# A four-block attention pipeline: bucket tiles of four heads, stacked by transfers, and a changed order of steps

**Profiler page.** The page is one execution under the profiler, slowest core; times in us unless marked ns, Lnnn a source line. Parts: engine busy times, 40 slices in busy tenths (PEclk is TensorE's granted clock), DMA queues, the critical chain, the costliest instruction groups (busy, mean ns, idle before and its releaser), DMA issues. The chain is left out here.

```text
span 2836.9 us, 64292 instructions
## 1 busy us (share of the span) xinstructions
PE 2414.7 (85%) x18180; PEld 1323.1 (47%) x18199; DVE 2232.0 (79%) x6591; ACT 2286.8 (81%) x4255; POOL 711.7 (25%) x565
## 2 busy tenths in 40 slices
PE   2888888888888337746699999999999999999997
PEld 1555555555555226614344444444444444444443
DVE  3788888788888576785488888888888888888887
ACT  1888888888888353317699999999999999999997
POOL 2334534544444101124311111111111111111114
PEclk7899999999999659977799999999999999999999
DMA  2000000000000100000011111211111121111113
GB/s 78 13 22 12 11 17 16 11 13 20 11 11 12 44 0 1 0 30 0 16 45 53 52 45 45 60 45 45 52 52 45 45 60 45 45 53 51 45 45 89
DMA packets 182540, 96.04 MB, mean 34 GB/s; under 512 B 22539, under 2 KB 179291, under 8 KB 182491
## 3 DMA queue, kind: packets, MB, share of 16 engines
q1 hardware_dynamic: 182491, 95.45, 12.0%
HBM read 78.10 MB, written 4.73 MB: 29 GB/s over the span
## 5 line engine op out<-in xcount | busy, mean ns | idle before, releaser
L1955 DVE TENSOR_TENSOR c_Hl<-c_HF,c_Hh 128x512 f16<-128x512 f32 x1028 | 679.6, 688 | 160.9 <-ACT c_Hh L1842 144.7
L1838 ACT ACTIVATE c_HF<-c_H,c_b 128x512 f32<-128x512 f32 x1028 | 711.0, 692 | 64.2 <-PE c_H L1777 44.3
L1842 ACT ACTIVATE c_Hh<-c_H,c_b 128x512 f16<-128x512 f32 x1028 | 706.4, 687 | 0.0
L1893 POOL TENSOR_TENSOR c_EX<-c_euler,c_D 128x16 f32<-128x16 f32 x65 | 188.6, 2902 | 1194.6 <-DVE c_D L1928 1194.6
L1775 PE MATMUL c_H<-c_Ch,SH 128*128 128x512 f16 x1028 | 390.1, 379 | 0.0
L1777 PE MATMUL c_H<-c_Ch,SH 128*128 128x512 f16 x1028 | 390.0, 379 | 0.0
L1776 PE MATMUL c_H<-c_Cl,SH 128*128 128x512 f16 x1028 | 390.0, 379 | 0.0
L1786 PE MATMUL c_Y<-c_Hh,SH 128*128 128x512 f16 x1024 | 388.1, 379 | 0.3 <-DVE c_Hl L1955 0.3
L1788 PE MATMUL c_Y<-c_Hl,SH 128*128 128x512 f16 x1024 | 388.1, 379 | 0.0
L1787 PE MATMUL c_Y<-c_Hh,SH 128*128 128x512 f16 x1024 | 388.1, 379 | 0.0
L692 DVE CUSTOM_DVE_ANT_0 a_T<-a_S,a_POS 128x128 f32<-128x128 f32 x1024 | 234.8, 285 | 48.0 <-PE a_S L436 41.0
(11 more groups left out here) (300 smaller groups left out, 4372.8 us busy)
## 6 DMA issues: line engine op xcount, KB each, us to landing
c_CWB<-c_rows SPq DMA_DIRECT2D x260, 256.0 KB, 4.1
a_QN<-a_QH SPq DMA_DIRECT2D x128, 32.0 KB, 1.9
a_KN<-a_KH SPq DMA_DIRECT2D x128, 32.0 KB, 1.8
out<-d_O SPq DMA_DIRECT2D x16, 256.0 KB, 2.3
a_QN<-a_QL SPq DMA_DIRECT2D x64, 32.0 KB, 1.9
a_KN<-a_KL SPq DMA_DIRECT2D x64, 32.0 KB, 1.8
CUR<-in_ctx SPq DMA_DIRECT2D x1, 1848.0 KB
c_rows<-c_CWR SPq DMA_DIRECT2D x65, 8.0 KB, 1.4
```

What stands on the lines that cost most here:

```text
L1838: act.activation(HF[:, k % 4, :], bH[k % 4][:, :], ACT.Gelu_apprx_tanh, bias=b1[:, g % EXPERTS, f:f + 1], scale=1.0 / WSCALE).then_inc(hf_ ...
L1842: act.activation(Hh[:, g % 2, f, :], bH[k % 4][:, :], ACT.Gelu_apprx_tanh, bias=b1[:, g % EXPERTS, f:f + 1], scale=1.0 / WSCALE).then_inc( ...
L1955: dve.tensor_tensor(Hl[:, g % 2, f, :], HF[:, k % 4, :], Hh[:, g % 2, f, :], ALU.subtract)\
```

**Timings so far.**

| what | before |
|---|---|
| median time of three runs | 2843.77 us |
| time of the profiled execution | 2838.59 us |
| its span in the trace | 2836.9 us |
| busy, whole span: TensorE / VectorE / ScalarE / GpSimd | 85% / 79% / 81% / 25% |
| blocks of attention | 16 |
| one block in the steady stretch (GpSimd's copy of X to XB starts at 516.46 us and at 571.14 us) | 54.68 us |

**Computes.**

```python
q, k, v = (split_heads(h @ W + b) for W, b in ((Wq, bq), (Wk, bk), (Wv, bv)))
scores = einsum('bhqd,bhkd->bhqk', q, k) / scale
pos_k = (rel_embeddings @ Wk + bk).reshape(64, nH, d)
c2p = take_along_axis(einsum('bhqd,hpd->bhqp', q, pos_k), c2p_pos)   # 64 buckets of distance
p2c = take_along_axis(einsum('bhkd,hpd->bhkp', k, pos_k), p2c_pos)
probs = softmax(scores + (c2p + swap(p2c)) / scale)
out = einsum('bhqk,bhkd->bhqd', probs, v) @ Wo + bo + hidden_states
out = layer_norm(out) * ln_scale + ln_bias        # then layer_norm(x + out)
```

**Patch.**

- A bucket tile now holds four heads, so there are 8 per block, one a step in steps 5 to 12 (before: 16, two a step in steps 6 to 13). ScalarE writes the high part and VectorE the rest to a staging buffer ST, over the same 128x512 shape each; 16 transfers of 32 partitions per block then stack ST into AB, whose order is now kind, pair, position.
- Waits for stacked queries and keys are per group of heads.
- The key projection moves from step 1 to 2, the value projections from step 2 to steps 10 to 13, one each; the splits move behind the exponentials and a step later on VectorE. The last norm step moves from step 9 to 14 and becomes a scalar_tensor_tensor.
- The weights V of the weighted sum have 16 columns per head, not 32.
- Four matmuls whose result is not used are added at the end of a block.
- The first eight sequences of x are loaded ahead of the rest, the engines wait for the early loads only, and some fills come later.

```diff
-TILES = 4 * NG
+TILES = 2 * NG
-NORM_STEPS = (2, 3, 4, 5, 6, 7, 9)
+NORM_STEPS = (2, 3, 4, 5, 6, 7, 14)
+TILE_STEPS = (5, 6, 7, 8, 9, 10, 11, 12)
+V_STEPS = (10, 11, 12, 13)
-EARLY_MAX = range(6, 14)
-VCOLS = 32
+EARLY_MAX = range(5, 13)
+VCOLS, TILE = 16, 32
...
-        HM = sb("HM", [P, 2, TOK], F16)
-        AB = sb("AB", [P, S, 2, NG, 2, NB], F16)
+        ST = sb("ST", [P, 2, 2, S, NG, NB], F16)
+        AB = sb("AB", [P, 2, 2, S, NG * NB], F16)
...
+            def stack_rows(i, nxt, kind):
+                hold(sp, spare_sp, ab_ok.sem, ab_ok.at(i, TILES * nxt + (kind + 1) * NG))
+                if nxt:
+                    hold(sp, spare_sp, g_ps.sem, g_ps.at(i, CHUNKS))
+                for h in range(HG):
+                    for low in range(2):
+                        at = 64 * (h // 2) + 32 * low
+                        sp.dma_start(AB[at:at + 32, kind, h % 2, :, :].rearrange("p s x -> p (s x)"),
+                                     ST[32 * h:32 * h + 32, kind, low, :, :, :].rearrange("p s g b -> p (s g b)"))\
+                            .then_inc(ab_in[kind].sem, 16)
...
             with nc.allow_non_contiguous_dma(reason="bias columns, once"):
-                for src, dst in loads + late:
+                for src, dst in loads:
                     sp.dma_start(dst, src).then_inc(loaded, 16)
+                for n in range(2):
+                    sp.dma_start(X[:, n * NB:(n + 1) * NB, :], tokens[:, n * NB:(n + 1) * NB, :]).then_inc(x_in, 16)
+                    if n == 0:
+                        sp.wait_ge(x_in, 16)
+                for src, dst in late:
+                    sp.dma_start(dst, src).then_inc(late_in, 16)
...
-            pe.wait_ge(loaded, LOADS)
+            pe.wait_ge(loaded, EARLY)
...
             def position_chunk(i, nxt, c):
                 if c == 0:
-                    pe.wait_ge(ab_ok.sem, ab_ok.at(i, TILES * (1 + nxt)))
+                    for done in ab_in:
+                        pe.wait_ge(done.sem, done.at(i, done.per * (1 + nxt)))
...
                     if u == 1 and not last:
-                        project_qk(i, 1)
+                        project_q(i, 1)
                     if u == 2 and not last:
-                        project_v(i, 1)
-                    for n in range(2 * (u - 6), 2 * (u - 6) + 2):
-                        if 0 <= n < TILES and not last:
+                        project_k()
+                    if u in V_STEPS and not last:
+                        project_v(V_STEPS.index(u))
+                    for n in tiles_of(u):
+                        if not last:
                             bucket_tile(i, 1, n)
...
+                    if u == UNITS + TAIL - 1 and not last:
+                        for _ in range(4):
+                            pe.matmul(bO[:, :], window[:, 0:P], table[:, 0:2, :, :].rearrange("p g k n -> p (g k n)"),
+                                      start=True, stop=True)
...
-                act.activation(HM[:, n % 2, :], bG[n % 2][:, :], ACT.Copy, scale=low_rows[:, :]).then_inc(hm_ok.sem, 1)
+                act.activation(ST[:, kind, 0, :, g, :], bG[n % 2][:, :].rearrange("p (s b) -> p s b", b=NB),
+                               ACT.Copy).then_inc(hm_ok.sem, 1)
...
-                dve.tensor_tensor(AB[:, :, kind, g, j, :], bG[n % 2][:, :].rearrange("p (s b) -> p s b", b=NB),
-                                  HM[:, n % 2, :].rearrange("p (s b) -> p s b", b=NB), ALU.subtract)\
-                    .then_inc(ab_ok.sem, 1)
+                dve.tensor_tensor(ST[:, kind, 1, :, g, :], bG[n % 2][:, :].rearrange("p (s b) -> p s b", b=NB),
+                                  ST[:, kind, 0, :, g, :], ALU.subtract).then_inc(ab_ok.sem, 1)
```

More of the change, by code:

```diff
@@ L58, in by_dve, with tiles_of @@
     return sum(1 for k, f in DVE_CHUNKS if k <= c)
+def tiles_of(u):
+    return [n for n, step in enumerate(TILE_STEPS) if step == u]
 def row_x(kind, g, j, b):
-    return ((kind * NG + g) * 2 + j) * NB + b
+    return ((kind * 2 + j) * NG + g) * NB + b
 class Count:
@@ L145, in attention_stage @@
         window = sb("window", [P, WIN], F16)
-        table = sb("table", [P, NG, 2, 2, P], F16)
-        low_rows = sb("low_rows", [P, 1])
+        table = sb("table", [P, NG, 2, P], F16)
         group_mask = sb("group_mask", [P, HG])
@@ L196, in attention_stage @@
         bM = bank("M")
-        loaded, consts = sem("loaded"), sem("consts")
+        loaded, late_in, x_in, consts, filled = (
+            sem(n) for n in ("loaded", "late_in", "x_in", "consts", "filled"))
         tab_ps, tab, built = sem("tab_ps"), sem("tab"), sem("built")
-        xb, xT_ps, xT_ok, v_ps, vn_ok, v_ok, kd_ok = (
-            Count(sem(n), 1) for n in ("xb", "xT_ps", "xT_ok", "v_ps", "vn_ok", "v_ok", "kd_ok"))
+        xb, xT_ps, xT_ok, vn_ok, v_ok, kd_ok = (
+            Count(sem(n), 1) for n in ("xb", "xT_ps", "xT_ok", "vn_ok", "v_ok", "kd_ok"))
+        v_ps = Count(sem("v_ps"), NB)
         qk_ps, hi_ok, lo_ok = (Count(sem(n), 2) for n in ("qk_ps", "hi_ok", "lo_ok"))
-        qn_in, kn_in = Count(sem("qn_in"), 16 * 3 * NG), Count(sem("kn_in"), 16 * 3 * NG)
+        qn_in, kn_in = ([Count(sem(n + str(g)), 16 * 3) for g in range(NG)] for n in ("qn_in", "kn_in"))
         a_ps, hm_ok = Count(sem("a_ps"), TILES), Count(sem("hm_ok"), TILES)
+        ab_in = [Count(sem("ab_in" + str(k)), 16 * 2 * HG) for k in range(2)]
         ab_ok = Count(sem("ab_ok"), TILES, credit=2)
@@ L237, in attention_stage @@
                   (dr["bv"].rearrange("(a n) -> a n", a=1).to_broadcast([P, H]), bv_all[:, :])]
-        late = [(dr["x"].rearrange("b s h -> s b h"), X[:, 0:B, :]), (dr["Wo"], Wo[:, :]),
+        tokens = dr["x"].rearrange("b s h -> s b h")
+        late = [(dr["Wo"], Wo[:, :]),
                 (dr["bo"].rearrange("(a n) -> a n", a=1).to_broadcast([P, H]), bo_all[:, :]),
                 (dr["ln_scale"].rearrange("(a n) -> a n", a=1).to_broadcast([P, H]), scale_all[:, :]),
-                (dr["ln_bias"].rearrange("(a n) -> a n", a=1).to_broadcast([P, H]), bias_all[:, :])]
-        EARLY, LOADS = 16 * len(loads), 16 * (len(loads) + len(late))
+                (dr["ln_bias"].rearrange("(a n) -> a n", a=1).to_broadcast([P, H]), bias_all[:, :]),
+                (tokens[:, 2 * NB:B, :], X[:, 2 * NB:B, :])]
+        EARLY, LATE = 16 * len(loads), 16 * len(late)
         @block.sync
@@ L268, in body @@
                 stack_keys(i, 1)
+                for kind in range(2):
+                    stack_rows(i, 1, kind)
             stack_queries(0, 0)
             stack_keys(0, 0)
+            for kind in range(2):
+                stack_rows(0, 0, kind)
             body(0)
@@ L282, in copy_block, with residuals @@
                 pool.tensor_copy(XB[:, :, :], X[:, bass.ds(at, NB), :]).then_inc(xb.sem, 1)
-            def residuals(i):
-                hold(pool, spare_pool, link_s.sem, link_s.at(i, 0))
+            def residuals(i, first):
+                if not first:
+                    hold(pool, spare_pool, link_s.sem, link_s.at(i, -3))
                 for vec, dst in ((bo_all, XO), (bias_all, XL)):
@@ L293, in spread_keys @@
                     hold(pool, spare_pool, s_ps.sem, s_ps.at(i, UNITS))
-                hold(pool, spare_pool, qn_in.sem, qn_in.at(i, qn_in.per * (1 + nxt)))
-                hold(pool, spare_pool, kn_in.sem, kn_in.at(i, kn_in.per * (1 + nxt)))
+                for done in qn_in + kn_in:
+                    hold(pool, spare_pool, done.sem, done.at(i, done.per * (1 + nxt)))
                 pool.tensor_copy(QS[:, :, :, :], QN[:, :, :, :].rearrange("p g s b -> p g b s"))
@@ L329, in _ @@
             const(pool.memset(term[64:96, 1:2], -1.0))
-            const(pool.memset(low_rows[:, :], 0.0))
-            const(pool.memset(low_rows[32:64, :], 1.0))
-            const(pool.memset(low_rows[96:128, :], 1.0))
             const(pool.memset(PS, 0.0))
[L334 to L338, removed]
             const(pool.memset(half[:, :], -0.5))
             assert n == CONSTS
-            pool.wait_ge(loaded, LOADS)
+            pool.wait_ge(x_in, 16)
             copy_block(0, 0)
+            pool.wait_ge(xb.sem, 1)
+            pool.memset(table[96:128, :, :, :], 0.0).then_inc(filled, 1)
+            pool.wait_ge(filled, 1)
+            pool.memset(QN[96:128, :, :, :], 1.0).then_inc(filled, 1)
+            pool.wait_ge(filled, 2)
+            pool.memset(KN[96:128, :, :, :], 1.0).then_inc(filled, 1)
+            pool.wait_ge(filled, 3)
+            pool.memset(V[:, :, :, :], 0.0).then_inc(filled, 1)
+            pool.wait_ge(filled, 4)
+            pool.memset(V[:, :, :, DH:DH + 1], 1.0).then_inc(filled, 1)
+            pool.wait_ge(filled, 5)
+            pool.memset(ET[:, 0, :, :], 0.0).then_inc(filled, 1)
+            pool.wait_ge(filled, FILLS)
             pool.wait_ge(built, BUILT)
@@ L356, in body @@
             def body(i, first=False, last=False):
+                if first:
+                    pool.wait_ge(x_in, 32)
```

(110 more changed lines are left out.)

17 lines of the change are left out of this document (8 added, 9 removed).

**After the run.** Run time went down by 3.0%.

The changed kernel takes 2756.28 us (median of four runs, 2755.02 to 2757.36) against 2844.47 us (four runs): ratio 0.9695, 95% interval 0.9678 to 0.9711. In two later sets of ten and twelve runs the kernel before had medians of 2840.42 and 2840.31 us, so the gain is 84 to 88 us.

The account below looks back on a forecast made before the run. No engine alone was taken to bound attention: TensorE, VectorE and ScalarE were busy 82 to 85%, with hand-overs between. From 2843.8 us, 65 us for fifteen blocks and 13 us for the start were subtracted: 2766 us, range 2735 to 2798 us.

Parts of the forecast that it names:

- a block of 50.4 us: Steady attention block: 4.3 us shorter, with TensorE busy 88% of it; over fifteen blocks 65 us.
- eight fewer tiles: Bucket tiles of a block: 5.5 us less on ScalarE and VectorE, 2.8 us on TensorE; the path gains 4.3 us.
- 1.4 us of cost a block: Four unused matmuls in each block: they give TensorE back about 1.4 us of the work saved.
- The start: Before the steady blocks: earlier beginning of the engines, less the cost of stacking, gives about 13 us net.
- near 10: Start of the kernel: engines begin near 10 us instead of waiting until 26.1 us for the last load.
- The stacking: At the start: 16 more transfers before the first position chunk cost 10 us, against some 8 us saved by fewer tiles.
- the stacked rows stay hidden: Within a block: second eight transfers take 5 us to issue, perhaps 2 to 3 us to land, and should stay hidden.
- the 10 us assumed: Within a block: the tiles end four steps, some 10 us, ahead of the first chunk.
- The bad way out: Before chunk 0: stacked rows land too late, TensorE waits 10 us in 15 blocks, about 2915 us; slower: 0.07.
- TensorE as the fullest engine of the block: Steady block: TensorE falls only to about 44.5 us, VectorE and ScalarE to about 40 us, so TensorE becomes tightest.

**Why the prediction was right in the time and wrong in its parts.**

The main cause of the 84 to 88 us is a steady block that takes 50.2 instead of 54.6 us, 15 times over, 67 us; the rest is the start, 18.0 us. No one edit makes the shorter block. Measured step by step on whole kernels: the four unused matmuls put alone into the kernel before save 9.3 us (2840.4 to 2831.1). Tiles of four heads with their transfers, the waits by group, the narrower weights V, the new start and the form of the norm step then save 43.4 us (to 2787.7). The moved steps save the last 31.4 us (to 2756.3). Of the 43.4 us the trace puts 18.0 us to the start and so about 25 us to the blocks. The form of the norm step alone changed nothing (2841.3 against 2840.3 us), and the narrower V takes 0.2 us a block off TensorE's work, which leaves most of the 25 us to the tiles and their transfers; neither the tiles nor the start were run by themselves. Read in that order the largest term of the block is the moved order.

Yet the same order put into the kernel before, with its sixteen tiles, costs 118 us. It gains its 2.0 us a block in steps 0 to 4 there too (10.91 to 8.89 us), and loses more behind them: the first tile waits 2.07 us for the stacked queries, and four norm instructions run into GpSimd's spreading of keys, take 6.42 us and hold TensorE up for 5.92 us.

- The prediction gave 2766 us, range 2735 to 2798; it came to 2756.28. It forecast a block of 50.4 us; it became 50.16.
- It said that eight fewer tiles take 5.5 us from ScalarE and VectorE and 2.8 us from TensorE, and that the path gains 4.3 us of that. This step failed. With the tiles halved and the step order left old, and the unused matmuls in both kernels, a block was only 1.6 us shorter (53.8 to 52.2 us), though ScalarE worked 5.4 us less. The estimate spread the gain over whole-block averages. Tiles stand only in steps 5 to 13. Steps 0 to 4 are TensorE's (99% busy) and the chunks ScalarE's (93%), and neither holds a tile. In steps 5 to 12 VectorE was 94% busy; it was relieved of 2.2 us of work there, stayed 90% busy, and the stretch became 1.5 us shorter. In steps 13 to 15 it was relieved of 1.65 us, and that was worth nothing: the stretch became 0.16 us longer, with TensorE waiting 1.03 us for the stacked rows. Over the block VectorE was relieved of 3.8 us and not 5.5: the splits took 4.7 us less (10.2 to 5.5), and four norm instructions took 0.9 us more. What stands in steps 5 to 12 in place of a full engine are hand-overs: in the changed kernel, where no engine is over 84% busy there, ScalarE waits 4.4 us for GpSimd's subtraction of the maximum (before 2.1) and TensorE 3.2 us for ScalarE's copies (before 1.5).
- It had no term for the moved steps. With the step order alone put back the changed kernel took 2787.68 us, 31.4 us more. The value projections leave the stretch where TensorE is full (1.03 us a block), the last norm step leaves the one where VectorE is (0.74 us). The worth of each move apart stays open.
- It booked the unused matmuls as 1.4 us of cost a block. They take 1.04 us, in a place where TensorE waited 0.96 us anyway, and they are a gain: without them the changed kernel took 2770.43 us, 14.2 us more, and put alone into the kernel before they saved 9.3 us. Before, the first score product of a block took 0.60 us and four transposes 1.06 us, at a clock of 0.86 in that stretch; with them 0.39 and 0.60 us at 1.00, that is 2.4 GHz all through. The two levels, 1.2 and 2.4 GHz, are also those that the Trainium skill states in "TensorE: Matmul & The Clock Gate", section "What's actually happening"; the traces agree as far as they go, with 1.06 against 0.60 us for the same four transposes; that is less than a factor of two.
- The start was put at 13 us and gave 18.0 (first position chunk 72.7 to 54.7 us). The beginning was right: 9.85 us for "near 10". The stacking was said to cost 2 us net; from the first work to the first chunk it went from 46.56 to 44.87 us instead, 1.7 us less. The first transfer comes 2.5 us sooner after the first work, and the first tile follows it by 4.7 us instead of 9.0, as it waits for its own group only; from the first tile to the first chunk it takes 5.1 us more, with TensorE waiting 10.10 us for the stacked rows.
- It said that the stacked rows stay hidden. Not quite. The second eight take 4.96 us to issue, as forecast, from 549.55 to 554.51 us of the trace, but between the last tile's split (done at 549.37 us) and the first chunk (556.43 us) lie 7.1 us, not the 10 us assumed. The chunk waits 0.47 us for them in the changed kernel, and 1.03 us with the old order. The bad way out, 10 us of waiting a block, did not come, but the slack is used up, and this wait is a part of what the halved tiles did not bring.
- TensorE as the fullest engine of the block was right: 43.5 of 50.16 us, against 40.2 and 40.6 us.

So the block came right by luck, through offsets: 4.3 us for a step that brought 1.6, nothing for the order, which brought 2.0, and the wrong sign for the unused matmuls, which brought 0.8.

**What to carry to other kernels.**

Cut a software pipeline into stretches before pricing a change: here an engine 82% busy over a block was 94% busy in one stretch, and work taken out of another stretch was worth nothing. Moving an instruction out of a full stretch can be worth more than halving work, but look at what it meets where it lands: the same moves saved 31 us behind the halving and cost 118 us without it, by a wait for transfers and by VectorE and GpSimd working side by side. Where TensorE waits a microsecond at the end of each block, look at the duration of the same instruction just behind the wait, in several blocks.

**What the runs showed of the hardware.**

GpSimd held VectorE up more than expected. A norm instruction of 128x128 takes 0.34 us; beside GpSimd's copy and spreading of keys three of every four took about 2.1 us (median 2155 ns as scalar_tensor_tensor, 2100 ns as tensor_scalar), which is about the time of one GpSimd instruction there (2.07 to 2.12 us). In the kernel before with the new step order four of them took 6.42 us, and 6.61 us in the other form. GpSimd's own instructions did not become longer: the copy takes 2.07 us in the changed kernel too, where the two don't meet. The Trainium skill, "SBUF — State Buffer", section "Who interferes with whom", says that a VectorE instruction with two SBUF inputs contends with a GpSimd instruction that reads SBUF. It says the same of one in a two-port mode, which tensor_scalar can enter, and that the one that comes second fully blocks. By that rule both forms can contend, and the traces agree with 6.42 and 6.61 us. One GpSimd instruction seems to be lost for each VectorE instruction issued behind it, three in a row of four, and not one for the row.

Without the unused matmuls, the same 0.96 us wait of TensorE was followed by products at the lower clock in 10 of 13 blocks and at the higher one in the others. Which blocks it strikes was not settled.
